# Attention before the feed-forward block, a seven-product first feed-forward matmul, and dequantising moved under attention

## The diff under test

Attention now runs first. Rows of x are normalised by VectorE (even row tiles) and ScalarE (odd ones); TensorE turns them in half row tiles, whose two parts are written straight from PSUM, so blocks 2 and 3 of x are turned inside units 0 and 1. Under every attention unit one of 32 weight chunks of each feed-forward matrix is loaded, dequantised, for fc1 combined into four sums, split, and stored to DRAM as bf16. V tiles are spread over the last three units of one group and the first three of the next. `wo_mm` now writes s to DRAM, while the operands of fc1 are made from x. The feed-forward block runs last, once for each half of the tokens (1024), 16 steps in each: fc1 of a step is a 2x2 block product (two halves of the 1024 inputs, two token blocks, two tiles of hidden columns) made of seven block products instead of eight (`PR`), whose sums VectorE forms (`y_sum`); both weight matrices are loaded from DRAM once per half. The two last fc2 steps are done tile by tile, with the end of the computation behind each tile. The number of fc2, q, k, v and Wo matmuls does not change.

```diff
+PR = [(0, 0), (1, 1), (4, 4), (3, 3), (5, 5), (6, 2), (2, 6)]
...
+def v_slots():
+    out = {u: {} for u in range(NU)}
+    for u in range(3):
+        out[u] = {i: (u + 1, i) for i in range(4)}
+    for g in range(1, NP // 2):
+        tiles = [(4 * g + i // 4, i % 4) for i in range(16)]
+        for u, places in enumerate([(0, 3), (0, 1, 3), (0, 1, 3), (0, 1, 3), (0, 1, 3), (0, 3)]):
+            for i in places:
+                out[8 * g - 3 + u][i] = tiles.pop(0)
+    return out
...
         @block.sync
+            def load_prep(k):
+                j = same_place(prep_at, k)
...
+                for kind in range(2):
+                    if j is not None:
+                        sync.wait_ge(plo[kind], j + 1)
+                    sync.dma_start(out=pint(k, kind), in_=fq[kind, k]).then_inc(pql[kind][k % 2], 16)
+                    sync.dma_start(out=pd(k, kind, 1024, 1024),
+                                   in_=fs[kind, k:k + 1, :].partition_broadcast(P)
+                                   ).then_inc(pql[kind][k % 2], 16)
+            def keep_prep(k):
+                for kind in range(2):
+                    sync.wait_ge(plo[kind], k + 1)
+                    dst, n = [(w1_sc, 3584), (w2_sc, 2048)][kind]
+                    sync.dma_start(out=dst[k], in_=po(k, kind, 0, n)).then_inc(pst[kind][k % 2], 16)
...
             load_x_rows(0)
+            sync.dma_start(out=ident[:], in_=identf).then_inc(ldi, 16)
+            load_chunk(0)
+            load_chunk(1)
+            load_x_rows(1)
...
             for u in range(NU):
+                if u >= 1:
+                    keep_prep(u - 1)
+                if u + 1 < NPAIR:
+                    load_prep(u + 1)
...
         @block.gpsimd
+            def p_sums(k):
+                a = lambda o: pd(k, 0, o, 256)
+                gpsimd.wait_ge(pdq[0], k + 1)
+                gpsimd.tensor_tensor(a(1024), a(0), a(768), ALU.add)
+                gpsimd.tensor_tensor(a(1536), a(256), a(0), ALU.subtract)
+                gpsimd.drain()
+                gpsimd.tensor_tensor(a(1280), a(1024), a(256), ALU.subtract)
+                gpsimd.drain()
+                gpsimd.tensor_tensor(a(1792), a(512), a(1280), ALU.subtract).then_inc(psm, 1)
+            def p_lo(k):
+                for kind in range(2):
+                    gpsimd.wait_ge(phi[kind], k + 1)
+                    o, n = [(256, 1792), (0, 1024)][kind]
+                    gpsimd.tensor_tensor(po(k, kind, n, n), pd(k, kind, o, n), po(k, kind, 0, n),
+                                         ALU.subtract).then_inc(plo[kind], 1)
...
             for u in range(NU):
+                if u >= 1:
+                    p_lo(u - 1)
                 for ci in SPLIT[u]:
                     split_lo(ci)
+                p_sums(u)
...
         @block.vector
             for u in range(NU):
                 nu = u + 1
                 masks(u)
                 if nu < NU:
                     min_q(nu)
...
                 states(u)
                 if nu < NU:
                     max_q(nu)
+                p_dequant(u, 0)
...
                 divide(u)
...
+                    p_dequant(u, 1)
                 if nu < NU:
                     min_k(nu)
                     max_k(nu)
...
         @block.scalar
             for u in range(NU):
...
                 k_rows(u)
...
+                if u >= 1:
+                    p_hi(u - 1)
                 if nu < NU:
                     soft(qmn, 0, TQ_O, nu, qln)
...
         @block.tensor
+            turn_x(0, 0, 8)
             for half in range(2):
                 proj_q(0, half)
             for half in range(2):
                 proj_k(0, half)
-            tensor.wait_ge(zev, 32 * NFB)
             for tt in range(4):
                 proj_v(0, tt)
+                if tt < 3:
+                    turn_x(1, *[(0, 2), (2, 5), (5, 8)][tt])
...
+            def y_half(g, r):
+                m = r // 2
+                wi, xi = PR[m]
...
+                for k in range(2 * (r % 2), 2 * (r % 2) + 2):
...
+                    inst = mm3(bank(ybank(g, m)), WB[:, a:a + 128], WB[:, a + 1792:a + 1792 + 128],
+                               HB[:, x:x + 512], HB[:, x + 3584:x + 3584 + 512],
+                               start=(k == 0), stop=(k == 3))
...
+            for g in range(NST):
+                for r in range(14):
+                    y_half(g, r)
+                    if 1 <= g < NST - 1:
+                        for k in z_after(r):
+                            z_mm(g - 1, k)
```

More of the change, by code:

```diff
@@ L21 @@
 NU = 32
-NFB = 16
+NSUB = 16
 EPS_LN = 1e-5
@@ L30 @@
 QB_O = 4160
[L31 to L38, removed]
+KB_O = 5184
+AM_O = 6208
+KN_O = 7232
+ST_O = 7744
+TQ_O = 8264
+TK_O = 8776
+OS_O = 9288
+PO_O = [10312, 12104]
+PD_O = [13896, 16384]
 WQ_O = 0
@@ L45 @@
 WO_O = 8192
-RW_N = 19456
[L48 to L61, removed]
+NM_O = 18432
+RS_O = 18944
+RT_O = [8192, 12288]
+PO2_O = [8192, 9984]
+PD2_O = [12288, 14336]
+RW_N = 19456
+XD_O = [0, 4096]
+XR_O = [16384, 15360]
+SE_O = 14336
+W1_O = [0, 3584]
+YO_O = [7168, 9216]
+YT_O = 11264
+U1_O = 13312
+W2_O = [8192, 10240]
+ZA_O = 12288
+ZB_O = 15360
+FX_O = 14336
+XB_O = 15872
+XH_O = 14336
+TH_O = 18432
+PR = [(0, 0), (1, 1), (4, 4), (3, 3), (5, 5), (6, 2), (2, 6)]
+YQ = [(0, 0), (1, 1), (0, 1), (1, 0)]
+PLAST = [None, 0, 1, 4, 3, 5, 6]
 CHUNKS = [("q", 0, 0), ("k", 0, 0), ("v", 0, 0), ("v", 0, 1)]
 for _p in range(1, NP):
-    CHUNKS += [("q", _p, 0), ("k", _p, 0)]
     if _p % 2 == 0:
         CHUNKS += [("v", _p // 2, 0), ("v", _p // 2, 1)]
+    CHUNKS += [("q", _p, 0), ("k", _p, 0)]
 CHUNKS += [("o", _j, 0) for _j in range(8)]
@@ L87, with prep_at, po_at, same_place @@
 SPLIT = cast_slots()
-def zbank(zi):
-    return 2 + (zi % 4 if zi < 32 else zi % 6)
+def v_slots():
[8 more added lines that the diff above has]
+    return out
+VT = v_slots()
+NPAIR = 2 * NSUB
+def prep_at(k):
+    if k % 2 == 0 or k == 1:
+        return 0
+    return 1 if k < 28 else 2
+def po_at(k):
+    return 1 if k % 2 == 1 and 3 <= k < 26 else 0
+def same_place(at, k):
+    return max([j for j in range(k) if at(j) == at(k)], default=None)
+NST = 2 * NSUB
+HSTEP = {1: 4, 4: 5, 7: 6, 10: 7}
+def turn_bank(b, j):
+    return 3 + (8 * b + j) % 5 if b < 2 else [3, 4, 5, 3, 4, 5, 2, 3][j]
+def fin_step(g):
+    return [2 * (g - 18), 2 * (g - 18) + 1] if 18 <= g < 26 else []
+def z_tile(k):
+    return k % 8, 1 - k // 8
+def z_after(r):
+    n = [0, 1, 1, 1, 2, 1, 1, 1, 2, 1, 1, 1, 2, 1]
+    return range(sum(n[:r]), sum(n[:r + 1]))
 def build_nc():
@@ new lines, in pint, with po, hx @@
+        def pint(k, kind):
+            at = prep_at(k)
+            if at == 0 and kind == 0:
+                return HI[:, PD_O[0]:PD_O[0] + 1024]
+            o = [PD_O, PD2_O, [WV_O, WQ_O]][at][kind]
+            return WI[:, o:o + 1024]
+        def po(k, kind, o, n):
+            if po_at(k):
+                a = 2 * PO2_O[kind] + o
+                return WB[:, a:a + n]
+            a = 2 * PO_O[kind] + o
+            return HB[:, a:a + n]
+        def hx(n, o, w):
+            return rw(XD_O[n % 2] + o, w) if n < 4 else rx(ZA_O + o, w)
@@ L258, in build_nc @@
         wod = sem("wod")
[L259 to L265, removed]
+        wev = sem("wev")
+        sst = [sem("sst%d" % i) for i in range(4)]
+        hrl = sem("hrl")
+        hxl = [sem("hxl%d" % i) for i in range(2)]
+        hsb = sem("hsb")
+        hxr = sem("hxr")
+        hxh = sem("hxh")
+        h2x = sem("h2x")
+        h2s = sem("h2s")
+        hmu = sem("hmu")
+        htm = sem("htm")
+        hhi = sem("hhi")
+        hlo = sem("hlo")
+        hos = sem("hos")
+        hrd = [sem("hrd%d" % i) for i in range(7)]
+        w1l = [sem("w1l%d" % i) for i in range(2)]
+        w2l = [sem("w2l%d" % i) for i in range(2)]
+        ypd = sem("ypd")
+        ycp = sem("ycp")
+        yad = sem("yad")
+        ysl = sem("ysl")
+        yhi = sem("yhi")
+        yop = sem("yop")
         zd = sem("zd")
         zev = sem("zev")
-        exl = [sem("exl%d" % i) for i in range(NEX)]
+        zxl = sem("zxl")
+        zxa = sem("zxa")
+        fpl = sem("fpl")
+        fpg = sem("fpg")
+        fpo = sem("fpo")
+        fps = sem("fps")
+        fxl = [sem("fxl%d" % i) for i in range(16)]
         gsi = sem("gsi")
@@ new lines, in _, with load_w2 @@
+            load_h(0)
+            load_h(1)
+            keep_2x(0)
+            for j in range(2):
+                sync.wait_ge(pst[0][j], 16 * (NPAIR // 2))
+            for n in range(4):
+                if n + 1 < 4:
+                    keep_2x(n + 1)
+                if n + 2 < 4:
+                    load_h(n + 2)
+                if n >= 2:
+                    sync.wait_ge(hlo, n + 1)
+                    sync.wait_ge(h2s, 16 * 4)
+                    load_w1(n - 2)
+            def load_w2(g):
+                o = 2 * W2_O[g % 2]
+                i = 2 * (g % NSUB)
+                sync.dma_start(out=XB[:, o:o + 4096].rearrange("r (c w) -> r c w", c=2),
```

(331 more changed lines are left out.)

951 lines of the change are left out of this document (471 added, 480 removed).

## The program it belongs to

```python
xn = layernorm(x)                                  # [8, 2048, 1024]
q, k = softplus(xn @ Wq.T) + 1e-6, softplus(xn @ Wk.T) + 1e-6     # 16 heads of 64
v = xn @ Wv.T
# causal linear attention, token by token
kv += k_t v_t^T;  z += k_t;  out_t = (q_t kv) / (q_t . z + 1e-6)
s = out @ Wo.T
# feed-forward block with 8-bit weights in groups of 128 rows, each group with a row of scales
h = layernorm(xn) * gamma + beta
y = silu(h @ ((fc1_q - 128) * scales1) + b1)       # 1024 -> 4096
z = y @ ((fc2_q - 128) * scales2) + b2             # 4096 -> 1024
return x + s * silu(xn + 0.5 * z)
```

## Where the time went without the edit

| what | value |
|---|---|
| median of 3 runs | 2325.19 us (2323.77 to 2325.44) |
| the profiled execution's own time | 2324.12 us |
| its span in the profile (slowest core) | 2322.6 us; the 8 cores 2313.0 to 2322.6 us |
| TensorE matmul busy | 2244.2 us, 97%, 12112 records |
| VectorE, ScalarE, GpSimd busy | 38%, 20%, 13% |
| share of the chain of waits that ended last | TensorE 90%, VectorE 3%, DMA 2% |
| mean DMA rate | 73 GB/s |

### One profiled run, no edit

One profiled execution on the slowest core, in us unless ns is written; L12 is line 12 of the kernel. 1 busy time (PEld: TensorE's weight loads), 2 busy tenths in 40 slices (PEclk: granted clock), 3 DMA queues, 4 the chain that ended last, 5 costly groups with the idle time before them and its releaser, 6 DMA issues.

```text
span 2322.6 us, 31848 instructions; the slowest of 8 cores (2313.0 to 2322.6 us)
## 1 busy us (share of the span) xinstructions
PE 2244.2 (97%) x12112; PEld 1188.9 (51%) x12112; DVE 890.3 (38%) x1553; ACT 464.9 (20%) x704; POOL 302.3 (13%) x166
## 2 busy tenths in 40 slices
PE   3879999999999999999999999999999999999998
PEld 2434444444444444444444445766766766775444
DVE  6834444444444443444434332233233233234111
ACT  2312211112111221112211111222222212222210
POOL 2111111110111111111111110000001001011222
PEclk9989999999999999999999999999999999999999
DMA  7033332222333223322222154011001001016552
GB/s 239 19 33 96 72 70 62 67 67 72 73 73 82 57 71 73 82 73 58 70 64 55 37 159 168 10 43 36 10 33 51 10 33 51 29 44 188 163 153 84
DMA packets 62036, 170.08 MB, mean 73 GB/s; under 512 B 6336, under 2 KB 6592, under 8 KB 61888
## 3 DMA queue, kind: packets, MB, share of 16 engines
q1 hardware_dynamic: 57632, 159.63, 25.6%
q10 hardware_dynamic: 4160, 8.39, 1.0%
q0 software_dynamic: 96, 0.02, 0.1%
HBM read 135.49 MB, written 32.52 MB: 72 GB/s over the span
## 4 chain that ended last, share of the span: by engine, by line
PE 90%; DVE 3%; DMA 2%; ACT 1%; issue 1%; DVEq 1%; SPq 0%; POOL 0%; ACTq 0%; POOLq 0%
PE PS L926 27%; PE PS L928 27%; PE PS L927 27%; PE PS L1026 3%; PE PS L1033 2%; DMA RW<-s 2%; PE PS L990 2%; PE PS L1010 1%; PE PS L998 1%; DVE RH L531 1%; DMA mask<-maskw 1%; DVE RH L608 1%; DVE RH L614 1%; ACT RH L823 0%; ACT RH L821 0%
## 5 line engine op out<-in xcount | busy, mean ns | idle before, releaser
L926 PE MATMUL PS<-RX,RW 128*128 128x512 bf16 x1792 | 681.5, 380 | 0.1
L927 PE MATMUL PS<-RX,RW 128*128 128x512 bf16 x1792 | 681.2, 380 | 0.0
L928 PE MATMUL PS<-RX,RW 128*128 128x512 bf16 x1792 | 681.0, 380 | 0.1
L926 PE MATMUL PS<-RW 128*128 128x512 bf16 x1024 | 390.3, 381 | 22.0 <-DVE RH L568 22.0
L928 PE MATMUL PS<-RW 128*128 128x512 bf16 x1024 | 390.3, 381 | 0.0
L927 PE MATMUL PS<-RW 128*128 128x512 bf16 x1024 | 390.3, 381 | 0.0
L571 DVE TENSOR_TENSOR RH<-PS,RH 128x512 f32<-128x512 f32 x480 | 316.0, 686 | 123.5 <-PE PS L928 113.4
L559 DVE TENSOR_TENSOR RW<-RW 128x512 bf16<-128x512 f32 x128 | 89.1, 698 | 558.7 <-ACT RW L801 554.3
L928 PEld LDWEIGHTS PS<-RX,RW 128*128 128x128 bf16 x1792 | 175.7, 98 | 212.8 <-issue 2.4
L926 PEld LDWEIGHTS PS<-RX,RW 128*128 128x128 bf16 x1792 | 175.9, 98 | 199.3 <-issue 3.1
L927 PEld LDWEIGHTS PS<-RX,RW 128*128 128x128 bf16 x1792 | 175.8, 98 | 198.5 <-issue 2.2
(11 more groups left out here) (82 smaller groups left out, 1527.7 us busy)
## 6 DMA issues: line engine op xcount, KB each, us to landing
RW<-s SPq DMA_DIRECT2D x64, 512.0 KB, 6.7
RW<-fc1q SPq DMA_DIRECT2D x32, 512.0 KB, 5.5
RW<-fc2q SPq DMA_DIRECT2D x32, 512.0 KB, 5.4
RW<-xt SPq DMA_DIRECT2D x16, 512.0 KB, 7.0
xn_sc<-RW SPq DMA_DIRECT2D x16, 512.0 KB, 3.7
RX<-xn_sc SPq DMA_DIRECT2D x4, 2048.0 KB, 10.4
z_sc<-RH ACTq DMA_DIRECT2D x4, 2048.0 KB, 8.4
o_sc<-RH SPq DMA_DIRECT2D x28, 256.0 KB, 2.0
```

The source lines that it names most:

```text
L926: tensor.matmul(out, lh, rh_, start=start, stop=False)
L927: tensor.matmul(out, lh, rl, start=False, stop=False)
L928: return tensor.matmul(out, ll, rh_, start=False, stop=stop)
```

## Forecast, written ahead of the run

The prediction took TensorE to bound the kernel and summed 2325 - 83 (fewer matmuls) - 29 (shorter start) + 12 (weight work under attention) = 2225 us, with a range of 2194 to 2262 us.

## Timing with the edit

Run time went down by 5.2%.

The kernel after the change took 2202.34 and 2206.09 us in its two undisturbed runs; in two others, of 2357.98 and 2439.1 us, four cores ran at a lower granted clock, and the ratios here leave such runs out. The ratio to the kernel before is 0.9481, with a 95% interval of 0.9454 to 0.9509: 2325.2 x 0.9481 = 2205 us, 121 us less. Measured again beside the fifth experiment the ratio was 0.9459 (0.9418 to 0.9499). The forecast was 2225 us, in a range of 2194 to 2262.

What follows compares the result with a forecast made beforehand.

Steps and rivals of the forecast that it cites:

- the same three terms: Whole kernel: 83 us saved by fewer fc1 matmuls, 29 us gained at the start, 12 us added to attention.
- Fewer matmuls, 83 us, as long as the added sums stay hidden: fc1: seven block products of eight leave 2688 of 3072 matmuls; 384 x 216 ns = 83 us less if VectorE's sums fit.
- 72 us are lost at the start, the new start loses 43, a gain of 29: First 300 us: 72 us lost before; after, 23 us until q plus 20 us in units 0 to 2; gain 29 us.
- the estimate for slow clock and VectorE's full queue in units 0 to 2: New start, first attention units: 20 us lost to slow clock and VectorE's queue being full.
- The weight work adds 12 us to attention, in the units without V: Attention: the load, dequantise, split, store, load chain has little slack in the 11 units without V, adding 12 us.
- The prediction's way to end slower: Attention: the weight chain paces all 32 units, 8 us more each, about 2469 us; chance of slower 0.04.
- The tail stays about as long: End of the kernel: its length stays about the same, with no time added or taken in the sum.
- The order of the stages alone moves no time: Whole kernel: with TensorE the bound, stage order alone is worth 0 us; the number of matmuls and the holes count.

Runs made afterwards that it cites:

- the fifth experiment: The kernel after the change with its whole-row store of token statistics replaced by three scattered GpSimd stores: ratio 0.9658 to the kernel before, 2246.7 to 2249.61 us.

## Review

### Why the prediction was right in direction and mechanism, and which term was too small

The change made the kernel 121 us faster (2325 to about 2204 us), and the main cause is the smaller number of matmuls in a stage that TensorE fills: fc1 needs 2688 in place of 3072, and the feed-forward stretch passes 4635 matmuls per 1000 us before and after. With one of the seven products computed twice, and nothing else changed, the kernel took 2281 to 2286 us, about 80 us more. The second cause is the shorter start, worth about 50 us. Attention gave about 10 us back. The forecast of 100 us had the same three terms, and its error lies in the second.

- *"Fewer matmuls, 83 us, as long as the added sums stay hidden"*: right. VectorE went from 42% to 48% busy in the feed-forward stretch, its sums take 0.69 us each, and TensorE is busy for all 1000 us.
- *"72 us are lost at the start, the new start loses 43, a gain of 29"*: the mechanism was right, this was the mis-sized term; it measured about 50. The old start lost 1425 - 6144 x 0.2157 - 128 x 0.13 = 83 us. The forecast took the 128 transposes among the records (one record each) at 216 ns; four of them follow each other in 0.13 us steps. The new start lost 22 us until the first q (25.8 us, less 4 of transposing) and, by an estimate from holes and granted clock, about 11 in the first units: holes of 4.6 and 0.4 us, the rest at half clock, as from 25.8 to 30 us, where the granted clock was 0.50. That is 33 in place of 43, because the estimate for slow clock and VectorE's full queue in units 0 to 2 was 20 us, and the queue's only long hold-up was 4.6.
- What made up the 50 us: 23 are the store of token statistics in pieces of 4 bytes. The forecast had them among the 72 us without seeing their cause, although the hole stood in the old trace. The old kernel with this store in runs of 16 numbers, and nothing else changed, took 0.990 of its time; the new one with the scattered store put back took 46 us more. Some 10 to 15 us belong to the turning of block 1 under q, k and V: with that block turned ahead of q the kernel took 2219 us, and q began at 44.9 us in place of 25.8. The rest, some 15 us, was not isolated; in the traces the first matmul comes at 16.2 us in place of 22.6, where the old kernel waited for its small loads.
- *"The weight work adds 12 us to attention, in the units without V"*: right in size and place. With 30 of its 32 chunks left out the kernel took 2194 us, 8 to 16 us less, and attention was some 9 us shorter in the profile. TensorE waits for k (VectorE's `max_k`) in exactly the 11 units without V, 9.8 us with the weight work and 3.6 without. The prediction's way to end slower was that VectorE stands behind a late load in every unit, 8 us each; it does stand behind late loads, but for 24 us in all, eight times, and not in every unit.
- *"The tail stays about as long"*: right, 7.0 us behind the last matmul after, 5.9 before.
- *"The order of the stages alone moves no time"*: too strong, as far as can be argued. What stands first decides what can fill the time in which the first blocks are made ready; with the fill of one block taken away 10 to 15 us came back. No run put the feed-forward block first again with the rest of the change, so what the order alone is worth was not shown.

### What to carry to other kernels

Where TensorE fills a stage to the last record, a scheme with fewer products is worth its matmuls at the measured pace, if the engine that forms the sums has room in that same stretch. Put at the start the work that needs least preparation and offers most filler, and turn or convert the next blocks under it. Look for small transfers whose pieces are single numbers: 16 KB of them cost 23 us, not where their result was read but in the loads beside them.

### What the runs showed of the hardware

Stores of single 4-byte numbers hold up other transfers that another engine issued: 3 x 8 KB landed after 45.9 us, and two 512 KB loads of SyncE, issued 3 us earlier, took 68.0 us where they took 23.5 in the same stretch of the change. In runs of 16 numbers 8 KB landed after 1.8 us. The Trainium skill, "DMA: Bandwidth & Descriptors", section "Rules for kernel authors", says that a non-contiguous last dimension becomes one descriptor per element, and its section "Issuing engines are not separate DMA queues" that transfers of all issuing engines run on the same 16 DMA engines; both durations agree with that, though the packet counts of the profile do not show the elements one by one.

The granted clock fell to its lower level (1.2 of 2.4 GHz) in attention also where TensorE did not wait. In the change, the mean over 10 us was 0.83 from 170 to 180 us, where TensorE was idle 2.7 us, but also from 330 to 340 and 390 to 400 us, where the profile has it busy throughout, as in the 10 us ahead of each. The kernel before (0.87 from 1490 to 1500 us) and the one without the weight work (0.84 from 330 to 340 us) show such stretches too, so they are not the change's; what brings them was not tried.
